# Fused Perceiver attention and MoE block: the softmax sums of the second head pair move to VectorE, and a ranking step moves within VectorE's order

### Which function is being tuned?

```python
xn, ln = layernorm(context), layernorm(latents)          # latents: the normed x
q = ln @ W_q
k, v = split(concat([xn @ W_kv, ln @ W_kv]))
sim = einsum('bhid,bhjd->bhij', rmsnorm(q) * SCALE, rmsnorm(k))
attn = softmax(where(mask, sim, -max), axis=-1)          # exp / its sum over the keys
x = x + einsum('bhij,bhjd->bhid', attn, v) @ W_out + b_out
# the first MoE: each token goes to its two best experts, by a rank within the expert
```

### What was edited?

VectorE now adds all twelve tiles for p = 1 as well, so that `denominators` has no product straight from `probs`. TensorE's value products of the last two tiles stand ahead of the transposes for the next batch instead of behind them. On VectorE, `place_choices` stands behind `normalize_attention(b, 1)` and `key_low` instead of ahead of them.

```diff
-SUMMED_DVE = (KT0, KT0 - 2)
+SUMMED_DVE = (KT0, KT0)
@@ TensorE, end of a batch
+                weigh_two(b, 1, KT0 - 2)
                 if b + 1 < B:
                     transposes(g + 4)
-                weigh_two(b, 1, KT0 - 2)
                 denominators(b, 1)
                 if b + 1 < B:
                     project_keys(g + 3)
@@ VectorE, end of a batch
                         if j == 7 and p == 1:
                             normalize_attention(b, 0)
-                        if j == 11 and p == 1 and b:
-                            place_choices(b - 1)
                 if b + 1 < B:
                     evac_turned(g + 4)
                 normalize_attention(b, 1)
                 if b + 1 < B:
                     key_low(g + 3)
                 else:
                     shared_multiply(0)
+                if b:
+                    place_choices(b - 1)
                 add_attention(b)
```

### Where does the old version spend its time?

How to read it: one execution, slowest core, us unless ns; L and a number is a source line. 1 busy time by engine, 2 the same in 40 slices (tenths; PEclk the granted TensorE clock), 3 DMA queues, 4 the chain that set the end, 5 groups by cost and what they waited for, 6 DMA issues and landing times.

```text
span 906.7 us, 13557 instructions
## 1 busy us (share of the span) xinstructions
PE 815.3 (90%) x4402; PEld 567.8 (63%) x4402; DVE 661.6 (73%) x1778; ACT 469.3 (52%) x894; POOL 280.8 (31%) x303
## 2 busy tenths in 40 slices
PE   5999999999899999899998799899977879999980
PEld 3854784487449545478864466666745638888870
DVE  6688579968995778845538566658698787777766
ACT  3678576857675772133322345364542317767750
POOL 3010010031011002255526860434342034767730
PEclk9999999999999999999999999999998789999995
DMA  7100002000000000779958100000000623546518
GB/s 254 47 21 28 1 1 70 1 1 1 24 1 2 24 1 22 291 229 294 285 116 274 59 24 1 1 24 0 24 1 0 217 56 114 207 166 243 196 53 283
DMA packets 47796, 82.91 MB, mean 91 GB/s; under 512 B 5648, under 2 KB 36368, under 8 KB 47472
## 3 DMA queue, kind: packets, MB, share of 16 engines
q1 hardware_dynamic: 39664, 60.15, 19.2%
q0 software_dynamic: 7632, 20.85, 7.8%
q10 hardware_dynamic: 432, 1.05, 0.3%
HBM read 60.14 MB, written 21.89 MB: 90 GB/s over the span
## 4 chain that ended last, share of the span: by engine, by line
PE 64%; DVE 16%; ACT 8%; issue 4%; DMA 3%; POOL 3%; SPq 0%; DVEq 0%; POOLq 0%; ACTq 0%
PE acc_psum L667 10%; PE ring_psum L655 8%; PE ring_psum L843 4%; PE ring_psum L624 3%; PE ring_psum L1059 3%; PE ring_psum L597 2%; PE ring_psum L905 2%; PE ring_psum L1081 2%; ACT h_parts L1731 2%; DVE prod L2283 2%; PE ring_psum L924 2%; PE ring_psum L625 2%; PE ring_psum L635 2%; PE ring_psum L698 2%; ACT h L1729 2%
## 5 line engine op out<-in xcount | busy, mean ns | idle before, releaser
L1440 ACT ACTIVATE probs<-ring_psum,mbias,rkey 128x512 f32<-128x512 f32 x128 | 89.4, 776 | 28.0 <-PE ring_psum L655 12.7
L667 PE MATMUL acc_psum<-probs,vals 128*64 128x512 f32 x384 | 95.7, 606 | 4.7 <-ACT probs L1440 4.7
L1886 DVE TENSOR_TENSOR psums<-psums,probs 128x1024 f32<-128x1024 f32 x72 | 88.1, 1224 | 10.4 <-ACT probs L1440 3.9
L459 POOL TENSOR_SCALAR rowhot<-iota,rrow,token 128x128 f16<-128x128 f32 x28 | 21.9, 796 | 184.3 <-DVE rtile L1978 184.3
L1313 POOL DMA_INDIRECT xg<-l_rows,source x40 | 47.5, 1188 | 56.6 <-DVE eslot L2431 44.7
L1326 POOL DMA_INDIRECT y_choices<-y,y_to x40 | 42.3, 1057 | 46.1 <-DVE y L2485 36.9
L1260 POOL DMA_INDIRECT xg<-h_rows,source x47 | 44.5, 946 | 38.3 <-PE acc_psum L835 15.6
L667 PEld LDWEIGHTS acc_psum<-probs,vals 128*64 128x64 f32 x384 | 23.6, 136 | 51.2 <-issue 42.4
L843 PE MATMUL ring_psum<-e_gu,xgT 128*128 x184 | 48.5, 386 | 2.2 <-issue 1.9
L1059 PE MATMUL ring_psum<-eT_parts,w_parts 128*128 128x320 f32 x288 | 47.0, 316 | 2.3 <-issue 2.3
L1440 ACT ACTIVATE probs<-ring_psum,lbias,rkey 128x512 f32<-128x512 f32 x64 | 44.1, 781 | 7.7 <-PE ring_psum L655 7.7
(11 more groups left out here) (424 smaller groups left out, 2110.6 us busy)
## 6 DMA issues: line engine op xcount, KB each, us to landing
w<-in_w SPq DMA_DIRECT2D x32, 512.0 KB, 6.1
y_rows<-ysb SPq DMA_DIRECT2D x47, 128.0 KB, 4.1
ctx_in<-in_ctx SPq DMA_DIRECT2D x8, 512.0 KB, 3.9
e_gu<-in_e_gu SPq DMA_DIRECT2D x1, 4096.0 KB, 14.2
ctx_t<-in_ctxT SPq DMA_DIRECT2D x8, 512.0 KB, 5.6
ctx_n<-in_ctx SPq DMA_DIRECT2D x8, 512.0 KB, 5.6
y_choices<-zeros SPq DMA_DIRECT2D x1, 4096.0 KB, 16.4
y_both<-y_choices SPq DMA_DIRECT2D x16, 256.0 KB, 5.8
```

Of the source, the lines that this page charges most:

```text
L667: last = pe.matmul(acc_psum[h * DH0:(h + 1) * DH0, m % 2, :], vals[:, j, (2 * p + h) * DH0:(2 * p + h + 1) * DH0], probs[:, n % NPROB, h, ...
L1440: act.activation(probs[:, n % NPROB, h, :], ring.bank(key), ACT.Exp, bias=lbias[:, :] if j < TB else mbias[:, b, j - TB:j - TB + 1], scale ...
L1886: dve.tensor_tensor(dst, dst, src, ALU.add).then_inc(psums_added, 1)
```

### What were the times without the change?

| | before |
|---|---|
| median of 3 runs | 913.42 us (906.38 to 914.76) |
| profiled execution, its own time | 908.46 us |
| its span | 906.7 us |
| PE busy | 815.3 us, 90% |
| DVE busy | 661.6 us, 73% |
| ACT busy | 469.3 us, 52% |
| mean granted TensorE clock | 0.968 |

### What happened to the run time?

Run time went up by 2.4%.

The changed kernel takes 933.83 us (median of 4 runs, 933.44 to 935.34) beside 913.14 us for the kernel before (median of 4 runs, 906.38 to 914.76): ratio 1.0237, 95% interval 1.0188 to 1.0286. It is slower, by about 20.7 us. TensorE ran 32 products fewer (4370 instead of 4402), as those straight from `probs` are gone, and yet its busy time rose from 815.3 to 821.5 us, while its share of the longer span fell from 90% to 88%.

What follows compares the result with a forecast made beforehand. TensorE was taken to bound the attention, with VectorE behind it at batch ends from the second on. A 0.4 us gain, then losses of 10.4 and 2.7, summed to 12.7 us slower: 926 us, range 917 to 933.

Steps and rivals of the forecast that it cites:

- The pass saved is more than paid back, as the denominator waits for VectorE's last add: Second batch's end: adds end at about 183.8 us, denominator products at 184.8, past the key projection's old start; loses 1.2 us.
- The query projection takes the bank of the ranks, which is held over the reciprocal and the low parts of the keys: Second batch: bank read by about 191.7 us, so queries, at 186.46 before, start 5.2 us later.
- The first batch gains 0.4 us: First batch: no choices to place and an early VectorE, an estimated gain of 0.4 us.
- The sum is 12.7 us: Whole kernel: 10.4 us lost in second and third batch, 2.7 in the last, 0.4 gained in the first.
- 2.0 us in the last batch: Last batch: shared products start at 348.8 us instead of 346.7, 2.0 us later; 2.7 us with the placing.
- The third batch costs what the second does: Third batch: same order as the second, so 10.4 us for both.
- TensorE gains nothing back further on: Behind each batch's end: no slack for the delay, as the next batch starts from those projections.

### Why was the prediction right in direction and too low in size?

The change made the kernel slower by 20.7 us (913.1 to 933.8 us, ratio 1.0237). The main cause is that TensorE now waits twice on VectorE at the end of a batch: for the last add of the softmax sums in every batch, and in the second and third batch for a PSUM bank that VectorE reads only behind its division. About half comes from each: with the choices placed ahead of the division again the kernel took 923.4 us, and with only the choices moved it took 926.4. Part of this, some 4 to 5 us, is the lower clock of TensorE for the work behind the idle time.

- *The pass saved is more than paid back, as the denominator waits for VectorE's last add.* Right. The adds were forecast to end at about 183.8 us in the second batch; TensorE was released at 183.83 after 2.85 us idle. With the sums changed alone the kernel was slower by 1.1%; with that wait filled by idle products (matrix products whose results nobody reads), so that the clock stayed up there, still by 0.6%.
- *The query projection takes the bank of the ranks, which is held over the reciprocal and the low parts of the keys.* Right. The bank was to be read at about 191.7 us and was read at 192.2; the query products started at 192.30. With only the two reads of that bank (0.2 us each) put back ahead of the division, the wait was gone and the kernel took 923.0 us.
- *The first batch gains 0.4 us.* It gained 0.34 us by the trace, but not for the reason given, a VectorE that is early: TensorE waited 1.36 us for the last add there too, a little less than the 1.7 us of the dropped pass. That the size came out is in part luck.
- *The sum is 12.7 us.* This step failed. It priced all work behind a wait at the speed of the trace before: denominator and key products 3.8 us in the second batch, shared products 3.5 us in the last. (One of its terms, 2.0 us in the last batch, is 2.1 by its own two times.) In the changed kernel the granted clock was 0.58 of full speed over the first 4.1 us behind the second batch's wait and 0.59 over 7.5 us in the last batch, a mean of its two levels of 2.4 and 1.2 GHz; the denominator and key products took 5.6 us, and the last batch's eight shared products 5.78 us instead of 3.70. By the traces the attention ended 20.4 us later. With the waits filled by idle products, the clock stayed at 1.00 behind them and the attention ended 14.2 us later, close to the 12.7 that were added up from waits alone. So the missing term is the clock: 6.2 us by these traces, of which 1.4 lie behind a wait for `probs` that the kernel before has as well, and 3.8 us by timed runs (933.8 to 930.1 us). It is what carried the time past the upper end of the range, 933 us. By the timed runs the kernel with filled waits is still 16.9 us slower than the one before; what makes up the 2.7 us over the traces' 14.2 is not shown.
- *The third batch costs what the second does.* Too low: the second added 6.3 us, the third 8.4, of which 1.4 us are the low clock behind the wait for `probs`. With the waits filled they added 5.7 and 5.6 us.

The Trainium skill, in "TensorE: Matmul & The Clock Gate", Part 1, has the gate fall to 1.2 GHz when TensorE has been idle and return once it is kept busy. At the ends of the batches the traces agree: in the changed kernel the clock fell there only behind waits, and with these filled it stayed at 1.00. Elsewhere they agree in part, since in the kernel before it also fell at 132 us, while TensorE was at work (below). The same page's section on HAM oscillation describes waits that bring the low clock back at every tile; in the changed kernel it came back at the ends of the last three batches.

The forecast that TensorE gains nothing back further on held: the attention ended 20.4 us later in the trace, and the whole kernel was 20.7 us slower by the timed runs.

Left open is the clock's exact price. The comparison of traces says more than the 3.8 us of the timed runs, but the stretch behind the attention, which no kernel here changes, differs by up to 6 us from one trace to another.

### What carries over to other kernels?

Before work goes from a full engine to one that has spare time on average, look where the second engine stands when its result is asked for: VectorE was 73% busy here and still last at the end of a batch. When an operation that reads a PSUM bank is moved back, count the takes of the ring to the next user of that bank; if there is room for the work only later, split it and read the bank early. Price a new wait of TensorE with its idle time and with what the low clock adds to the work behind it.

### What did the runs show of the hardware?

Waits of nearly one length did not all have the same result. In the changed kernel the second batch's wait of 2.85 us for the sums was followed by key products of 2.08 us for four (1.19 before), while the wait of 2.85 us for the bank in the same batch was followed by query products at their usual 0.40 us a pair; a wait of 2.54 us in the next batch was followed by 0.63 us. With the sums changed alone, the third batch's wait of 2.86 us left the clock up. And the third batch's wait of 2.72 us for `probs` left it up in the kernel before, but was followed in the changed kernel by value products of 2.64 us for four (1.74 before). So the low clock behind waits this short cannot be counted on, nor ruled out; a range has to hold both.

The clock also fell without a wait. In the kernel before, in the second batch, it was at half from 132.3 to 135.5 us, with TensorE busy all that time and idle for no more than 0.14 us at a stretch in the 10 us ahead; there it had run sixteen short products (1.84 us in all) and the first scores. The scores took 0.70 us a pair instead of 0.40:

```profile
128.88 1.84 PE L635 MATMUL ring_psum<-headsel,ksq 128*128 128x2 f32 x16
...
131.24 0.40 PE L655 MATMUL ring_psum<-qlo,khi 64*128 64x512 f32 x2
...
133.61 0.70 PE L655 MATMUL ring_psum<-qlo,khi 64*128 64x512 f32 x2
```

The kernel with filled waits shows the same at 221.2 us, in the third batch. Why it fell there is open. It cost the kernel before next to nothing, as TensorE's next wait for `probs` was 1.39 us long, where the changed kernel, with the clock up at that place, waited 2.81.
